# A whole four-layer model in one kernel: early drive products in Mamba, fp16 high/low values in attention, decays left in PSUM in the SSD

**Profiler page.** The page is one execution under the profiler, slowest core; times in us unless marked ns, Lnnn a source line. Parts: engine busy times, 40 slices in busy tenths (PEclk is TensorE's granted clock), DMA queues, the critical chain, the costliest instruction groups (busy, mean ns, idle before and its releaser), DMA issues. The chain is left out here.

```text
span 9916.3 us, 110188 instructions
## 1 busy us (share of the span) xinstructions
PE 8267.6 (83%) x25350; PEld 3807.6 (38%) x25479; DVE 6298.9 (64%) x8124; ACT 4770.5 (48%) x8649; POOL 4828.6 (49%) x2827
## 2 busy tenths in 40 slices
PE   5888888888888888876879999998878887888878
PEld 2333333333333333332334444443544444544435
DVE  4988888888888888885650101001138886688851
ACT  3555555555555555552024444445245554455551
POOL 0887888887887887772740000000015554355520
PEclk7999999999999999998989999999879998789889
DMA  2222322232223222220010000000320000000004
GB/s 84 91 90 89 89 88 88 88 90 89 88 90 91 88 88 88 90 89 26 0 51 9 0 9 1 1 1 3 136 74 9 8 8 20 29 8 7 8 4 170
DMA packets 288077, 540.63 MB, mean 55 GB/s; under 512 B 40234, under 2 KB 41846, under 8 KB 283158
## 3 DMA queue, kind: packets, MB, share of 16 engines
q1 hardware_dynamic: 287766, 537.41, 17.2%
HBM read 490.83 MB, written 46.47 MB: 54 GB/s over the span
## 5 line engine op out<-in xcount | busy, mean ns | idle before, releaser
L1059 POOL TENSOR_TENSOR m_seen<-m_state,m_c_wide 128x1024 f32<-128x1024 f32 x1024 | 2405.6, 2354 | 611.2 <-DVE m_state L972 565.2
L751 PE MATMUL m_y_ps<-m_seen,k_ident 128*128 128x512 f32 x4096 | 2181.4, 657 | 100.5 <-DVE m_driven L957 83.0
L855 ACT ACTIVATE m_fade_ps<-m_dt,m_decay 128x512 f32<-128x512 f32 x2051 | 1396.1, 687 | 1429.5 <-DVE m_state L972 1428.7
L972 DVE TENSOR_TENSOR_SCAN m_state<-m_fade_ps,m_carried,m_driven 128x512 f32<-128x512 f32 x1536 | 1887.4, 1270 | 202.6 <-DVE m_driven L957 186.3
L751 PEld LDWEIGHTS m_y_ps<-m_seen,k_ident 128*128 128x128 f32 x4096 | 822.3, 206 | 833.9 <-issue 683.3
L1504 ACT ACTIVATE at_weight<-at_score_ps 128x512 f32<-128x512 f32 x1024 | 611.5, 597 | 913.1 <-PE at_score_ps L1448 770.6
L1464 PE MATMUL at_out_ps<-at_weight,at_q 128*128 128x512 f32 x2048 | 1045.8, 592 | 0.0
L957 DVE TENSOR_TENSOR m_driven<-m_dtu,m_b_ps 128x1024 f32<-128x1024 f32 x768 | 925.9, 1206 | 39.3 <-issue 36.0
L1523 DVE COPY at_raw<-at_out_ps 128x512 f32<-128x512 f32 x32 | 22.1, 692 | 1293.0 <-PE at_out_ps L1464 1293.0
L1051 POOL TENSOR_TENSOR m_pooled<-m_dtu,m_b_copy 128x1024 f32<-128x1024 f32 x256 | 603.5, 2357 | 180.4 <-DMA m_b_copy<-rows_dram 178.7
L972 DVE TENSOR_TENSOR_SCAN m_state<-m_fade_ps,m_carried,m_pooled 128x512 f32<-128x512 f32 x512 | 637.6, 1269 | 78.6 <-ACT m_fade_ps L855 75.4
(11 more groups left out here) (503 smaller groups left out, 14570.1 us busy)
## 6 DMA issues: line engine op xcount, KB each, us to landing
m_c_wide<-rows_dram SPq DMA_DIRECT2D x1027, 256.0 KB, 3.2
m_b_copy<-rows_dram SPq DMA_DIRECT2D x257, 256.0 KB, 4.0
f2x_ring<-in_L_ffn_weight SPq DMA_DIRECT2D x32, 1024.0 KB, 5.7
f3x_ring<-in_L_ffn_weight SPq DMA_DIRECT2D x32, 1024.0 KB, 5.4
normed_dram<-ln_normed SPq DMA_DIRECT2D x97, 256.0 KB, 2.0
m_normed<-normed_dram SPq DMA_DIRECT2D x66, 256.0 KB, 3.5
k_x<-in_x SPq DMA_DIRECT2D x8, 1024.0 KB, 11.9
m_again<-normed_dram SPq DMA_DIRECT2D x32, 256.0 KB, 3.4
```

The lines of the kernel that those rows point to most:

```text
L751: nc.tensor.matmul(y_ps[h][:], const.ident[:], seen[:, n % AHEAD, h, :], start=False, stop=(n == NS - 1)).then_inc(y_done, 1)
L855: nc.scalar.activation(fade_ps[k % BANKS][:], dt[v][:, h, :], ACT.Exp, scale=decay[:, h, n:n + 1]).then_inc(fade_done, 1)
L972: nc.vector.tensor_tensor_scan(state[:, n % AHEAD, h, :], fade_ps[(2 * n + h) % BANKS][:], drive, carried[v][:, h, n:n + 1], ALU.mult, ALU ...
L1059: nc.gpsimd.tensor_tensor(seen[:, n % AHEAD, :, :], state[:, n % AHEAD, :, :], c_wide[:, n % AHEAD, :].unsqueeze(1).to_broadcast([CH, HALV ...
```

**Old kernel.**

| what | value |
|---|---|
| time, median of 3 runs | 9906.86 us (9904.32 to 9909.39) |
| profiled execution | 9918.13 us, its span 9916.3 us |
| busy over the span | TensorE 83%, VectorE 64%, ScalarE 48%, GpSimd 49% |
| Mamba, 0 to 4300 us | TensorE 3433 us busy, VectorE 3720, ScalarE 2341, GpSimd 3280, granted clock 0.91 |
| attention, 5197 to 6804 us | TensorE 1601 us busy, VectorE 100, ScalarE 704, GpSimd 35, granted clock 1.00 |
| SSD, 7460 to 9500 us | TensorE 1675 us busy, VectorE 1649, ScalarE 1113, GpSimd 991, granted clock 0.88 |
| SSD, VectorE's scalars of a tile (L2415) | 60 instructions of 1.26 us, 76 us |
| 512-wide VectorE subtraction into bf16 (L1251) | 0.68 us each |

**Task.**

```python
# layer 0: two Mamba scans over 4096 tokens (x and x with its channels regrouped), 4 images
def step(h, inp):                                   # 256 channels x 16 states
    dt_t, B_t, C_t, u_t = inp
    dA = jnp.exp(dt_t[..., None] * A)
    h = dA * h + (dt_t * u_t)[..., None] * B_t[:, None, :]
    return (h, jnp.einsum('bdn,bn->bd', h, C_t))
# layer 1: a grouped involution, layer 2: attention over 4096 tokens of 128, then experts
sim = jnp.einsum('blh,bmh->blm', q, q) * scale
sim = jnp.where(diag[None, :, :], jnp.float32(-1000000000.0), sim)
out = jnp.einsum('blm,bmh->blh', softmax(sim, axis=-1), q)
# layer 3: an SSD forwards and one backwards (4 heads of 64, 64 states), then experts
Y_diag = jnp.einsum('bcln,bcsn,bchls,bcshp->bclhp', Cc, Bc, Lmat, xc)   # xc = xh * dt
states = jnp.einsum('bcln,bclh,bclhp->bchpn', Bc, decay_st, xc)
new = states + carry * chunk_decay
Y_off = jnp.einsum('bcln,bchpn,bclh->bclhp', Cc, prev, jnp.exp(Acs))
```

**Change tried.** In Mamba the product for the next own state is issued ahead of the scans of this one, with three buffers in place of two; GpSimd's four states are 2, 5, 9 and 12 in place of 2, 5, 8 and 12, and the Silus of the next tile come one or two states earlier. In attention values and weights are each split into an fp16 high and an fp16 low part, the two weight parts on VectorE, and three fp16 matmuls take the place of one in fp32; there are four score banks, scores run three blocks ahead, and the end of an image is spread over the next one. In the SSD ScalarE leaves the decays in PSUM and VectorE reads them there; the product `xdd` and the scalars of a tile go to GpSimd; TensorE makes the decays of a chunk later in its list and waits for the product before (`mix_done`), not for the exponential before.

```diff
-    SHARED = (2, 5, 8, 12)
+    DRIVES = 3
+    SHARED = (2, 5, 9, 12)
...
+                def drive(k, v, q):
+                    dve.wait_ge(b_wide, LEAD + q * len(OWN) + k + 1)
+                    before = LEAD + (q * STEPS + 2 * OWN[k - DRIVES] + 2 if k >= DRIVES else q * STEPS)
+                    dve.wait_ge(scan_done, before)
+                    nc.vector.tensor_tensor(driven[:, k % DRIVES, :, :], dtu[v][:],
+                                            b_ps[(len(OWN) * v + k) % 2][:].unsqueeze(1).to_broadcast([CH, HALVES, TILE]), ALU.mult
+                                            ).then_inc(driven_done, 1)
                 def scan(n, v, q):
...
                     if n == 0:
                         dve.wait_ge(dtu_done, LEAD + 2 * (q + 1))
+                        drive(0, v, q)
                     if n in OWN:
                         k = OWN.index(n)
-                        dve.wait_ge(b_wide, LEAD + q * len(OWN) + k + 1)
-                        dve.wait_ge(scan_done, LEAD + 2 * (s - 1))
-                        nc.vector.tensor_tensor(driven[:, k % 2, :, :], dtu[v][:],
-                                                b_ps[k % 2][:].unsqueeze(1).to_broadcast([CH, HALVES, TILE]), ALU.mult
-                                                ).then_inc(driven_done, 1)
+                        if k + 1 < len(OWN):
+                            drive(k + 1, v, q)
...
-                    nc.tensor.matmul(out_ps[c % 2][:], q[b % 2][:, m, :], weight[:, g % SLOTS, :],
-                                     start=(m == 0), stop=(m == KEYS - 1)).then_inc(values_done, 1)
+                    nc.tensor.matmul(out_ps[c % 2][:], v_high[b % 2][:, m, :], w_high[:, g % SLOTS, :],
+                                     start=(m == 0), stop=False)
+                    nc.tensor.matmul(out_ps[c % 2][:], v_low[b % 2][:, m, :], w_high[:, g % SLOTS, :],
+                                     start=False, stop=False)
+                    pe.wait_ge(w_done, g + 1)
+                    nc.tensor.matmul(out_ps[c % 2][:], v_high[b % 2][:, m, :], w_low[:, g % SLOTS, :],
+                                     start=False, stop=(m == KEYS - 1)).then_inc(values_done, 1)
...
+                def split_weight(g):
+                    dve.wait_ge(exp_done, g + 1)
+                    if g >= SLOTS:
+                        dve.wait_ge(values_done, g - SLOTS + 1)
+                    nc.vector.tensor_copy(w_high[:, g % SLOTS, :], weight[:, g % SLOTS, :]).then_inc(w_split, 1)
+                    dve.wait_ge(w_split, g + 1)
+                    nc.vector.tensor_tensor(w_low[:, g % SLOTS, :], weight[:, g % SLOTS, :], w_high[:, g % SLOTS, :],
+                                            ALU.subtract).then_inc(w_done, 1)
...
-                    pe.wait_ge(mix_exp, LEAD + c)
+                    pe.wait_ge(mix_done, LEAD + c)
...
-                    nc.scalar.activation(mix[u][:], seg_ps[:], ACT.Exp).then_inc(mix_exp, 1)
+                    nc.scalar.activation(seg_ps[:], seg_ps[:], ACT.Exp).then_inc(mix_exp, 1)
...
-                    nc.vector.tensor_tensor(xdd[u % 2][:], tok,
-                                            now[k][:, sub(u), DTD, :].unsqueeze(2).to_broadcast(wide), ALU.mult
-                                            ).then_inc(xdd_done, 1)
...
-                    nc.vector.tensor_tensor(mix[u][:], mix[u][:],
+                    nc.vector.tensor_tensor(mix[u][:], seg_ps[:],
                                             cb[u % 2][:].unsqueeze(1).to_broadcast([CH, HEADS, CH]), ALU.mult
                                             ).then_inc(mix_done, 1)
...
+                def take_scalars(t, k):
+                    r = t + 1
+                    at = placed(pool, r)
+                    pool.wait_ge(state_done, LEAD + SUBS * HEADS * (r - 1))
+                    nc.gpsimd.tensor_tensor(now[k][:].rearrange("p s f h -> p (s f h)"),
+                                            scalars[:, bass.ds(at * SUBS, SUBS), :, :].rearrange(
+                                                "p s f h -> p (s f h)"),
+                                            ones_col[:].to_broadcast([CH, SUBS * 4 * HEADS]), ALU.mult).then_inc(now_done, 1)
+                def leave(t, k, u):
+                    c = 4 * t + u
+                    wide = [CH, HEADS, HD]
+                    pool.wait_ge(xdt_done, LEAD + c + 1)
+                    pool.wait_ge(state_new, LEAD + c - 1)
+                    nc.gpsimd.tensor_tensor(xdd[u % 2][:], xdt[u % 2][:],
+                                            now[k][:, sub(u), LEFT, :].unsqueeze(2).to_broadcast(wide), ALU.mult
+                                            ).then_inc(xdd_done, 1)
...
                 def tile(t, k, first, last):
                     segments(t, k, 2)
                     fade(t, k, 0)
+                    leave(t, k, 0)
                     segments(t, k, 3)
                     if not first:
                         gates(t - 1, 1 - k)
                     fade(t, k, 1)
+                    leave(t, k, 1)
                     if not last:
+                        take_scalars(t, 1 - k)
                         segments(t + 1, 1 - k, 0)
                     fade(t, k, 2)
+                    leave(t, k, 2)
...
```

More of the change, by code:

```diff
@@ L582, in build_mamba @@
         soft_small = part.sb("soft_small", [CH, TILE])
-        driven = part.sb("driven", [CH, 2, HALVES, TILE])
+        driven = part.sb("driven", [CH, DRIVES, HALVES, TILE])
         pooled = part.sb("pooled", [CH, HALVES, TILE])
@@ L733, in widen_b @@
                 def widen_b(k, b, r):
-                    n = OWN[k]
+                    n, bank = OWN[k], (len(OWN) * b + k) % 2
                     if k == 0:
@@ L739, in widen_b @@
                     pe.wait_ge(driven_done, LEAD + r * len(OWN) + k - 1)
-                    nc.tensor.matmul(b_ps[k % 2][:], pick[:, n:n + 1].to_broadcast([CH, CH]), bc[b][:], start=True, stop=True
+                    nc.tensor.matmul(b_ps[bank][:], pick[:, n:n + 1].to_broadcast([CH, CH]), bc[b][:], start=True, stop=True
                                      ).then_inc(b_wide, 1)
@@ L772, in tile @@
                                 finish(it - 1, it)
[L773 to L776, removed]
+                            if n == 0:
+                                widen_b(2, v, q)
+                            if n in OWN[:-3]:
+                                widen_b(OWN.index(n) + 3, v, q)
+                            elif n in OWN[:-1]:
+                                widen_b(OWN.index(n) + 3 - len(OWN), 1 - v, q + 1)
                             if n >= 2:
@@ L1367, in build_attention @@
     NEVER = -30000.0
-    TURN_AT, SPREAD_AT = 4, 0
+    SCORES, AHEAD = 4, 3
+    BELOW = -0.25
+    SPREAD_AT, SCALE_AT, DIAG_AT, ADD_AT, TURN_AT, TAKE_AT = 8, 12, 16, 20, 24, 27
     with Part(nc, "at") as part:
@@ L1372, in build_attention @@
         q_low = [part.sb(f"q_low{e}", [CH, TOK], F16) for e in range(2)]
-        q = [part.sb(f"q{e}", [CH, KEYS, CH]) for e in range(2)]
+        v_high = [part.sb(f"v_high{e}", [CH, KEYS, CH], F16) for e in range(2)]
+        v_low = [part.sb(f"v_low{e}", [CH, KEYS, CH], F16) for e in range(2)]
         strip = part.sb("strip", [CH, DIAG + TILE], F16)
@@ L1376, in build_attention @@
         weight = part.sb("weight", [CH, SLOTS, TILE])
+        w_high = part.sb("w_high", [CH, SLOTS, TILE], F16)
+        w_low = part.sb("w_low", [CH, SLOTS, TILE], F16)
+        below = part.sb("below", [CH, 1])
         row_sum = [part.sb(f"row_sum{e}", [CH, TPB, KEYS]) for e in range(2)]
@@ L1382, in build_attention @@
         ones = part.sb("ones", [CH, CH])
-        score_ps = [part.ps(f"score_ps{k}", [CH, TILE]) for k in range(3)]
+        score_ps = [part.ps(f"score_ps{k}", [CH, TILE]) for k in range(SCORES)]
         out_ps = [part.ps(f"out_ps{k}", [CH, TILE]) for k in range(2)]
         share_ps = part.ps("share_ps", [CH, TILE])
-        turn_ps = [part.ps(f"turn_ps{k}", [CH, TILE]) for k in range(2)]
-        (q_loaded, made, high_done, low_done, turned, q_copied, scores_done, exp_done, values_done, evicted,
+        turn_ps = part.ps("turn_ps", [CH, TILE])
+        (q_loaded, made, high_done, low_done, turned, v_split, q_copied, scores_done, exp_done, w_split, w_done,
+         values_done, evicted,
          total_done, share_done, diag_done, spread, scaled, added) = part.sems(
-            "q_loaded made high_done low_done turned q_copied scores_done exp_done values_done evicted "
+            "q_loaded made high_done low_done turned v_split q_copied scores_done exp_done w_split w_done "
+            "values_done evicted "
             "total_done share_done diag_done spread scaled added")
@@ L1425, in _ @@
             def _(pe):
-                pe.wait_ge(made, 5)
+                pe.wait_ge(made, 6)
                 def turn(b, n):
@@ L1476, in _ @@
                     turn(0, n)
-                scores(0)
-                scores(1)
+                for g in range(AHEAD):
```

(85 more changed lines are left out.)

88 lines of the change are left out of this document (46 added, 42 removed).

**Estimate beforehand.** VectorE was taken to bound Mamba and the SSD, and TensorE attention, with VectorE nearly level. Savings of 150 + 180 + 180 = 510 us gave 9395 us, with a range of 9250 to 9560.

**Outcome.** The edit saved 3.6% of the run time.

The changed kernel takes 9550.6 us (median of 4 runs, 9544.3 to 9551.47) beside 9908.1 us of the kernel before: a ratio of 0.9638, with a 95% interval of 0.9621 to 0.9655, or 357.5 us less.

| stage, from and to | before | after | less |
|---|---|---|---|
| Mamba, first to last scan | 231.7 to 4431.9, 4200.2 us | 233.0 to 4269.9, 4036.9 us | 163 us |
| attention, first score to last eviction | 5194.6 to 6803.9, 1609.3 us | 5044.4 to 6464.3, 1419.9 us | 189 us |
| SSD forwards, first to last state update | 7397.0 to 8381.4, 984.4 us | 7053.7 to 8031.9, 978.2 us | 6 us |
| SSD backwards, the same | 8521.4 to 9515.8, 994.4 us | 8164.0 to 9141.1, 977.1 us | 17 us |

A forecast was written before the change was run, and what follows sets the result against it.

The forecast's parts named there:

- three savings of 150, 180 and 180 us: Mamba's product issued one state early, 150 us; attention's three fp16 matmuls, 180 us; the SSD's relief of VectorE, 180 us.
- 186 us of waiting behind the product just issued: Mamba: VectorE's scans stood idle 186.3 us behind that product; issued one state early, it is finished when its scan comes.
- 36 that ScalarE and GpSimd take back: Mamba: ScalarE's decays and GpSimd take back some of the 186.3 us, so 150 us was counted.
- the discount: Attention: about 220 us saved over 1024 blocks, counted as 180 because VectorE and TensorE would be nearly level.
- Three fp16 matmuls: Attention: they take 0.64 us in place of 0.86, so a block goes from 1.50 to about 1.29 us.
- the danger that the prediction named, casts slowed by GpSimd: Attention: VectorE's casts slow to about 1.07 us beside GpSimd, blocks take 1.9 us, 400 us more; slower had chance 0.03.
- VectorE is the limit: SSD: VectorE, busy 1649 of 2040 us, sets the stage, so taking work off it saves time; 180 us counted.
- 300 us off VectorE: SSD: VectorE loses xdd (0.41 us times 256), the scalars (76 us) and 0.46 us times 256 of the mix product.
- 0.69 was said: SSD: with the decays read from PSUM, VectorE's mix product should fall from 1.15 to 0.69 us.
- TensorE's order, the wait for the product before and a busier GpSimd: SSD: these, with GpSimd busier beside the convolution, give back part of the 300 us, leaving 180.

**Why the prediction held at the edge of its range, and where it failed.**

The prediction was 9395 us, in a range of 9250 to 9560, as three savings of 150, 180 and 180 us. The kernel took 9550.6 us, 9.4 us inside the upper end. It is faster by 357.5 us, 70% of the 510 forecast, and nearly all of that comes from Mamba (163 us) and attention (189 us). The SSD gave 6 + 17 = 23 us of its 180, and that is the main miss. What took the gain is the changed order of the lists at the end of an SSD tile. With that order alone mended, GpSimd's norm ahead of the tile's last `xdd` and TensorE's decays of the next tile ahead of the output projection, the kernel took 9417.65 us, 133 us less. The two passes then took 913 and 914 us where the kernel before needs 984 and 994, so 151 us less.

- **Mamba, right in cause, the size in part luck.** The forecast was 186 us of waiting behind the product just issued, less 36 that ScalarE and GpSimd take back. Issued a state earlier, the product cost the scans nothing in the profile after, and the stage is 163 us shorter. But the new waits are far more than 36 us: the scans' idle time behind ScalarE's decays rose from 85 to 147 us, the product now waits 60.6 us for `dtu` from GpSimd (1.4 before), the step `m_dt` 41.6 us (5.5 before), and the gating 83 us (66 before), some 170 us in all. Gains that the sum did not name made up for it: VectorE's wait for ScalarE's copy of B and C fell from 73.8 to 9.8 us, 36 us that stood ahead of the products without a visible cause went, and VectorE's busy time in the stage fell by 43 us (3754 to 3711). The earlier Silus and GpSimd's changed state (9 in place of 8) came in the same change, and no run takes them apart.
- **Attention, right in cause, the discount for another reason.** Three fp16 matmuls at 0.215 us take the place of 0.86 us of the fp32 product, as forecast, and a block starts every 1.295 us in place of 1.506, 216 us over 1024 blocks. The stage is 189 us shorter against 180 said. The prediction took 40 us off because VectorE and TensorE would be nearly level. In fact VectorE came to 1251 us of 1422 beside TensorE's 1397; 24 us were lost at three places, where one weight instruction of VectorE stood 8.15 to 8.30 us beside a GpSimd subtraction of 8 us, and TensorE waited 7.0 to 7.7 us for it. This is a small dose of the danger that the prediction named, casts slowed by GpSimd; GpSimd is busy only 35 us of the stage. The cast took 0.44 us on the mean, not 0.57: that mean of the kernel before mixes 27 casts of 0.42 us without GpSimd beside them and five of 1.38 us with it. Some 12 us more lie ahead of the first score, between the stages (22.5 us from VectorE's subtraction of the first image to the first score, 10.6 before); there the turns of the first image now alternate with the splits of the values, over one PSUM bank in place of two.
- **The SSD, the step that failed.** The step is "VectorE is the limit", and so 300 us off VectorE, of which 180 were to be kept. The relief was nearly as large as said: the mix product fell from 1.156 to 0.680 us (0.69 was said), and VectorE's busy time in the two passes fell from 844 and 843 us to 711 and 712, 264 us in all. But the passes became only 6 and 17 us shorter, so 241 of the 264 us were given back. The prediction named the danger ("TensorE's order, the wait for the product before and a busier GpSimd") and priced it at 120 us. VectorE also wasn't the limit by itself: TensorE was busy 818 of the 984 us of a pass before, and waited 158 us for VectorE. Less work on VectorE can shorten those waits alone, and the changed lists filled them with others.
- **What took it.** It was the order at the end of a tile. GpSimd's norm of the tile before was queued behind the new last `xdd`, which waits for a VectorE product behind the convolution (2.57 us of idle time in one tile). TensorE's projection waited for that norm in each of 31 tiles (38.9 us a pass, 1.8 before), and the next tile's decays, which stood ahead of it before, now stood behind it. Moving the norm alone gave 105 us, moving the decays alone 89, both 133. With both, TensorE's idle time in the forward pass fell from 153 to 110 us and its busy time from 825 to 803, at a granted clock of 0.94 in place of 0.91.
- **What is not ruled out.** With the five fp32 projections of a tile replaced by fp16 ones on constants, TensorE's busy time fell by 41 us a pass and the passes by 14 and 12 us, at a granted clock of 0.84 in place of 0.91: TensorE's own work isn't all that sets the pass, but a part may be its. With `xdd` and the scalars put back on VectorE, 88 us of work a pass, the passes were only 6 and 9 us longer; but that edit also frees the norm from the `xdd` ahead of it, so it doesn't price VectorE's load alone.
- **The move to GpSimd was no gain in the old order.** With `xdd` and the scalars on GpSimd but the decays in SBUF and TensorE and ScalarE in the order of before, the passes took 1009 and 1007 us, longer than before the change. VectorE had 72 us less to do in a pass, but TensorE then waits 144 us a pass for GpSimd's sum of squares in place of 158 for VectorE. Its idle time is as before (165 beside 166 us), and its busy time is 26 us longer, at a granted clock of 0.87 in place of 0.91.
- **Open.** Which part of the rest, the decays in PSUM with the faster mix product, TensorE's later decays or ScalarE's order, wins the 30 us from there to the changed kernel, and what holds a pass at 913 us with the end of the tile mended, were not tried. TensorE's wait for the mix product, which the change also brought, stands at 52 us a pass in both and was not tested by itself. The gains in Mamba and attention are read from the stages of the two traces, not from runs with one of them undone.

**What to carry to other kernels.**

A product that is taken off the busiest engine and put on another is worth what its new place in that engine's list allows: look at what stands behind it in the list, and who waits for that, before counting the microseconds freed. When an engine's busy time falls and the span doesn't, list the waits of the other engines against those of before; a wait that went from one time to every tile (here the projection for the norm) names the place to mend, and here mending it took moving a few lines. Compare idle and busy time of TensorE apart: with the same matmuls its busy time in a pass was 803 us at a granted clock of 0.94 and 825 at 0.91, so the mended wait brought back more than its own length. Where the next tile's first work can go ahead of a wait for the last tile's end, put it there.

**What the runs showed of the hardware.**

The exponential of attention (128x512, PSUM to SBUF) went from a mean of 597 to 687 ns when its bias became a column in SBUF: 92 us over 1024 of them. TensorE's waits in the stage name VectorE alone, so it was off the path here. The Trainium skill, on the page "ScalarE: Activation LUTs", section "What ACT_TABLE_LOAD costs", says that each such pointer operand adds about 93 ns; the 90 ns here agree.

The mix product, 512 wide, took a mean of 1156 ns in the forward pass with both operands in SBUF and 680 ns with one of them in PSUM. Of the 256 before, the 83 with no GpSimd instruction beside them took 681 ns on the mean; in the changed kernel all 256 have one beside them and still take 680. With the decays put back in SBUF it was 1095 ns. The Trainium skill, on the page "GPSIMD Engine Reference", section "1. Specifications", says that GpSimd contends with VectorE instructions that have two SBUF inputs; these numbers agree. The convolution, with two SBUF operands still, stayed at 1.07 to 1.08 us.

A short VectorE instruction can stand as long as the GpSimd instruction beside it. In attention three weight instructions of 128x512, a cast and two subtractions, took 8.15, 8.30 and 8.30 us beside GpSimd's 128x4096 subtraction of 8.0 to 8.3 us, where their medians are 0.43 and 0.69 us.

The granted clock, a mean of stretches at the full level (2.4 GHz, 1.0) and the half level (1.2 GHz, 0.5), differed between kernels with the same stage. With less matmul work in it, the projections made cheap, it was 0.84 in the SSD passes, beside 0.91 and 0.92 in the changed kernel and 0.94 with the end of the tile mended.
